# A two-layer graph attention kernel: TensorE's loop begins with dense tiles, and VectorE's last three rounds run in another order

**Trace summary.** One profiled execution on the slowest core, in us unless ns is written; L12 is line 12 of the kernel. 1 busy time (PEld: TensorE's weight loads), 2 busy tenths in 40 slices (PEclk: granted clock), 3 DMA queues, 4 the chain that ended last, 5 costly groups with the idle time before them and its releaser, 6 DMA issues.

```text
span 1714.3 us, 54301 instructions
## 1 busy us (share of the span) xinstructions
PE 1660.8 (97%) x22528; PEld 1330.5 (78%) x22528; DVE 1335.4 (78%) x1608; ACT 606.9 (35%) x913; POOL 873.9 (51%) x912
## 2 busy tenths in 40 slices
PE   7999999999999999999999999999999999999985
PEld 6887887878878788888887878788787877888864
DVE  3888787777878878888888778778778777778665
ACT  5333333333433333334443333333333333333321
POOL 2445454554544555546666545445444445455455
PEclk9999999999999999999999999999999999999998
DMA  6344444434444344364554334334433433443333
GB/s 210 81 119 125 112 122 129 120 115 118 128 127 112 115 135 118 118 174 119 165 147 114 100 101 111 102 89 110 109 92 100 115 97 100 105 107 88 91 84 88
DMA packets 126576, 197.58 MB, mean 115 GB/s; under 512 B 19344, under 2 KB 60304, under 8 KB 126352
## 3 DMA queue, kind: packets, MB, share of 16 engines
q1 hardware_dynamic: 126352, 194.14, 40.8%
HBM read 76.62 MB, written 50.33 MB: 74 GB/s over the span
## 4 chain that ended last, share of the span: by engine, by line
PE 95%; DVE 2%; issue 1%; POOL 1%; DMA 0%; ACT 0%; POOLq 0%; SPq 0%; DVEq 0%
PE ps_d L421 29%; PE ps_d L423 28%; PE ps_d L422 28%; PE ps_s L442 6%; PE ps_y L460 5%; POOL e_s L805 0%; DVE row_max L674 0%; DVE e_s L678 0%; DVE e_s L667 0%; DMA w_stage<-wqkv 0%; DMA x_res<-hidden 0%; DVE xt_l L714 0%; DVE row_sum L683 0%; DVE stats L767 0%; DVE x_res L762 0%
## 5 line engine op out<-in xcount | busy, mean ns | idle before, releaser
L421 PE MATMUL ps_d<-xt_h,wqk_l 128*128 128x512 f32 x1024 | 410.5, 401 | 9.5 <-DVE xt_l L714 9.5
L423 PE MATMUL ps_d<-xt_h,wqk_h 128*128 128x512 f32 x1024 | 408.9, 399 | 0.0
L422 PE MATMUL ps_d<-xt_l,wqk_h 128*128 128x512 f32 x1024 | 404.8, 395 | 0.0
L805 POOL TENSOR_TENSOR e_s<-e_s,row_inv 128x1024 f32<-128x1024 f32 x128 | 241.2, 1906 | 133.3 <-DVE row_inv L687 133.3
L811 POOL TENSOR_TENSOR v_s<-v_s,b_v 128x512 f32<-128x512 f32 x128 | 167.4, 1309 | 235.6 <-ACT v_s L579 235.5
L850 POOL TENSOR_TENSOR x_res<-x_res,b_p 128x512 f32<-128x512 f32 x128 | 193.5, 1514 | 139.5 <-DMA x_res<-hidden 73.4
L714 DVE TENSOR_TENSOR xt_l<-x_in,xt_h 128x512 fp32r<-128x512 f32 x128 | 172.5, 1351 | 112.8 <-ACT xt_h L562 112.4
L421 PEld LDWEIGHTS ps_d<-xt_h,wqk_l 128*128 128x128 f32 x1024 | 193.0, 189 | 57.1 <-DVE xt_l L714 9.5
L422 PEld LDWEIGHTS ps_d<-xt_l,wqk_h 128*128 128x128 f32 x1024 | 193.3, 189 | 46.8
L690 DVE STREAM_TRANSPOSE t_p<-e_s 128x512 f32<-128x512 f32 x256 | 167.1, 691 | 79.3 <-POOL e_s L805 79.2
L423 PEld LDWEIGHTS ps_d<-xt_h,wqk_h 128*128 128x128 f32 x1024 | 193.3, 189 | 45.0
(11 more groups left out here) (43 smaller groups left out, 2231.6 us busy)
## 6 DMA issues: line engine op xcount, KB each, us to landing
p_t<-t_p SPq DMA_DIRECT2D x512, 128.0 KB
x_in<-x_t SPq DMA_DIRECT2D x64, 256.0 KB, 3.1
x_res<-x SPq DMA_DIRECT2D x64, 256.0 KB, 2.8
hidden<-z_s SPq DMA_DIRECT2D x64, 256.0 KB, 2.0
hidden_t<-z_t SPq DMA_DIRECT2D x64, 256.0 KB, 2.2
x_in<-hidden_t SPq DMA_DIRECT2D x256, 64.0 KB, 2.0
x_res<-hidden SPq DMA_DIRECT2D x64, 256.0 KB, 2.7
out<-z_s SPq DMA_DIRECT2D x64, 256.0 KB, 2.1
```

What stands on the lines that cost most here:

```text
L421: nc.tensor.matmul(ps, lhs_l(t), rhs_h(t), start=(t == 0), stop=False)
L422: nc.tensor.matmul(ps, lhs_h(t), rhs_l(t), start=False, stop=False)
L423: last = nc.tensor.matmul(ps, lhs_h(t), rhs_h(t), start=False, stop=(t == KT - 1))
L805: nc.gpsimd.tensor_tensor(e, e, row_inv[b][:].unsqueeze(2).to_broadcast([P, H, NODES]), ALU.mult).then_inc(normed, 1)
```

**Timings so far.**

| what | value |
|---|---|
| median of 3 runs | 1727.17 us (1721.67 to 1727.66) |
| the profiled execution | 1716.19 us, span of the core 1714.3 us |
| TensorE matmuls busy | 1660.8 us, 97% of the span |
| VectorE / GpSimd / ScalarE busy | 78% / 51% / 35% |
| chain that ended last | TensorE 95%, VectorE 2%, issue 1%, GpSimd 1% |
| granted TensorE clock, mean | 0.993 |

**Task.**

```python
# x: 128 graphs x 64 nodes x 512, 16 heads of 32
qkv = (x @ Wqkv + bqkv).reshape(b, n, 3, h, dh)
mask = adj + jnp.eye(n, dtype=adj.dtype) > 0
scores = jnp.einsum('bhnd,bhmd->bhnm', q, k) * scale
scores = jnp.where(mask[None, None], scores, jnp.finfo(scores.dtype).min)
attn = jax.nn.softmax(scores, axis=-1)
y = jnp.einsum('bhnm,bhmd->bhnd', attn, v)
out = y.reshape(b, n, e) @ Wproj + bproj
x = _layernorm(x + out)        # layer 0, then the same with layer 1's weights
```

**Change tried.** TensorE's scores move from the head of a round to its end: the first ones stand ahead of the loop, and each round computes those that the next round used to begin with (`2 * BOTH` ahead). In the loop the order of the matmuls stays as it was, but the branch back now lies between the scores and the dense tiles. In rounds without dense tiles the scores stand ahead of the projection. VectorE in the last three rounds (`ending`) makes `y_l` ahead of the transposes, and takes the residuals and statistics one round later, between the shift and the sums of the next softmax.

```diff
@@ TensorE
             for t in range(TILES + 2, TILES + 4):
                 pe.wait_ge(v_copied, t - TILES - 1)
                 qk_tile(t, 0)
+            pe.wait_ge(masked, BOTH)
+            scores(first, BOTH)
 
             def slots(s):
                 par = 1 - (s.k // GROUP) % 2
                 tiles = NEXT_TILES[s.p // BOTH]
                 more = s.has(s.tile_pair(tiles[0]))
-                if s.has(BOTH):
-                    if s.p == GROUP - BOTH:
-                        pe.wait_ge(qk_kept, s.tiles(TILES - 1))
-                    pe.wait_ge(masked, s.count(BOTH))
-                    pe.sem_inc(passed, 1)
-                    scores(s, BOTH)
+                def later_scores():
+                    if s.has(2 * BOTH):
+                        if s.p == 0:
+                            pe.wait_ge(qk_kept, s.tiles(TILES - 1))
+                        pe.wait_ge(masked, s.count(2 * BOTH))
+                        pe.sem_inc(passed, 1)
+                        scores(s, 2 * BOTH)
 
                 if more:
...
                         values(s, plus + BOTH)
+                if not more:
+                    later_scores()
 
                 if s.k == 0:
                     pe.wait_ge(wp_low, 2 * s.layer + 2)
...
                     project(s, plus)
+                if more:
+                    later_scores()
@@ VectorE
+            def keep_yl(s):
+                dve.wait_ge(yh_kept, s.count(BOTH))
+                for i in range(BOTH):
+                    nc.vector.tensor_tensor(by_graph(y_l[i]), ps_y[:, :, i, :, :], by_graph(y_h[i]).bitcast(FP32),
+                                            ALU.subtract).then_inc(yl_kept, 1)
+
+            def residuals(s, start):
+                for plus in range(start, start + BOTH):
+                    add_residual(s, plus)
+                    moments(s, plus)
+
             def slots(s):
+                ending = not s.has(s.tile_pair(NEXT_TILES[s.p // BOTH][0]))
                 if s.has(BOTH):
                     dve.wait_ge(t_ready, s.both(1, HALVES))
                     dve.wait_ge(s_done, s.both(2))
                     shift_both(s, BOTH)
+                if ending and s.has(2 * BOTH) is False:
+                    residuals(s, -BOTH)
+                if s.has(BOTH):
                     sum_both(s, BOTH)
+                if ending:
+                    keep_yl(s)
+                if s.has(BOTH):
                     dve.wait_ge(shuffled, s.both(1, MOVES))
                     transpose_both(s, BOTH)
-                dve.wait_ge(yh_kept, s.count(BOTH))
-                for i in range(BOTH):
-                    nc.vector.tensor_tensor(by_graph(y_l[i]), ps_y[:, :, i, :, :], by_graph(y_h[i]).bitcast(FP32),
-                                            ALU.subtract).then_inc(yl_kept, 1)
+                if not ending:
+                    keep_yl(s)
...
-                for plus in range(BOTH):
-                    add_residual(s, plus)
-                    moments(s, plus)
+                if not ending or not s.has(BOTH):
+                    residuals(s, 0)
```

**Effect.** The edit cost 2.0% of the run time.

The changed kernel took 1758.9 us (median of 4 runs, 1757.2 to 1760.68), the kernel before 1725.2 us beside it: a ratio of 1.0197, 95% interval 1.0172 to 1.0222. The change made the kernel about 34 us slower. The profiled executions differ a little more, by 41.2 us (span 1755.5 us against 1714.3).

The account below looks back on a forecast made before the run. TensorE was taken to bound the kernel nearly everywhere. Gains of 19 us at back edges and 7 us at the end, 26 us off 1727.17, rounded with a little more for possibly worse edges in unprofiled runs, gave 1699 us; range 1687 to 1714.

Parts of the forecast that it names:

- The gain of 19 us at the back edges: At TensorE's ten loop back edges, nearly all of about 22 us lost there was to come back, counted as 19 us.
- the 16.9 us of "issue": TensorE's ten waits in the score matmuls, five back edges in each layer, read as instructions arriving late.
- with a dense tile after the branch the same number of instructions lasts several times as long: Behind the branch back, dense matmuls use up instructions more slowly than 128 scores, gone in 1.5 us; basis for 19 us.
- A branch bubble may return some: At the back edges, a branch bubble, now behind short matmuls, might return some of the loss; given no separate size.
- The forecast of a slower kernel: Near 1737 us: dense tiles stopped like scores, another microsecond per branch, end's gain eaten by last normalisation; slower, chance 0.03.
- The 7 us at the end: In the last rounds, early y_l gains about 4 us in each of two, scores skip a projection wait; 7 us net.
- the way that the prediction named and undercounted: At the end, later residuals make GpSimd normalise the last pair only behind the previous round's layer norm and reload; no separate size.

Follow-up runs that it names:

- The instruction added at the head of the body: The changed kernel with a hint of the branch back at the head of TensorE's loop body: 1744.52 us, ratio 1.0101 to the kernel before.

**Why the prediction was wrong.**

**Main cause.** The change put TensorE's branch back behind 128 score matmuls, which are over in 1.6 us, where 48 long dense matmuls of 0.233 us stood before. In every run compared here the first matmul behind the branch came 2.5 to 4.2 us after a block of instructions began to load, and TensorE went on meanwhile with what was already queued. In the profile before, the 48 long matmuls hid this wait wholly: the load began 2.6 to 3.4 us before the first score. After, it began only 0.7 to 1.2 us behind the last score, TensorE stood 3.7 to 4.9 us at each of ten back edges, 44.1 us in all, and the matmuls after the gaps ran at a granted clock of 0.50, in stretches of 3.4 or 6.8 us an edge, about 20 us more. The loss at back edges rose from 22.6 to 64.1 us, by as much as the profiled span rose (41.2 us); in another profile of the same old loop it was 31.0 us, which fits the 34 us between the medians. With the branch moved into the middle of the dense stretch, the order of the matmuls unchanged, the kernel took 1702.3 us instead of 1758.9; with 12 long matmuls ahead of the branch in place of 24, 1710.9 us, and each wait was then 2.9 us shorter than with none, for 2.8 us of matmuls.

**The gain of 19 us at the back edges: wrong in sign.** The prediction expected nearly all of the loss there back, since the scores would no longer stand behind the branch. It read the 16.9 us of "issue" rightly as instructions coming late, but took the visible wait for all of it. Two waits stand at each edge: the one for the branch's target, in which the branch's record lasts 3.6 to 4.1 us, hidden and so in no row of the waits, and the one for the block of instructions after it, which showed after exactly 51 or 119 scores. With the loop's head put 17 instructions ahead of a block's end, the visible wait moved to exactly 7 matmuls at all ten edges. The step that failed is "with a dense tile after the branch the same number of instructions lasts several times as long": true for the second wait, which did go, but it looked only at what follows the branch and not at what runs ahead of it.

**"A branch bubble may return some": right in kind, mis-sized.** Of the 22 us lost before, 19 were counted as gained, which left at most 3 us for a wait behind the branch at ten edges; it measured 44.1 us, and 64.1 with the slower matmuls. The forecast of a slower kernel, late instructions that stop the dense tiles, named the mechanism; at 1737 us and a chance of 0.03 it priced the wait by the visible 2 us.

**The 7 us at the end: mis-sized, 0.7 us.** The early `y_l` and the early scores worked: TensorE's wait for `y_l` fell by 11.8 us, from 14.8 to 3.0. The mixes took nearly all of that back: the last one stood 9.1 us for its probabilities, two others 2.2 us longer than before. Most of the 9.1 us is the late residuals' doing, by the way that the prediction named and undercounted: GpSimd waited 8.1 us for the late statistics, and normalised the last softmax behind the norm and the reload. With the residuals left in their place, the stretch from the last round with dense tiles to the end took 74.2 us in place of 78.6 (78.9 before), so 4.7 us of the 7 were there to be had (one run). The last rounds alone, on the loop of before, gave 0.9993 of its time (0.9965 to 1.0022).

**What stays open.** The instruction added at the head of the body shortened the ten waits only from 44.1 to 29.7 us (1744.5 us); one of two loads at each edge went, and the other still began only when the scores ended. Why it began so late is not shown, nor why a load begins no more than about 3.4 us ahead even with 48 long matmuls queued.

**What to carry to other kernels.**

In a kernel like this one, try the back edge of a long loop (here 2,875 TensorE instructions; no shorter one was tried) in the middle of the longest instructions: with 5.6 us of queued matmuls ahead of the branch and long ones behind it the waits there were 0 to 1.0 us, with 128 short ones ahead 3.7 to 4.9 us. A wait that these profiles show behind a branch is only what the queue left uncovered (with 2.8 us queued 0.9 to 2.1 us showed, where the branch's record lasted 3.7 to 4.9), so before moving a branch ask what was hiding the rest. And when one engine's work is delayed to free another, follow the engines that wait for the delayed result into the next round.

**What was not expected of the hardware.**

The cover is one for one at first and then ends: per back edge 4.4 us of wait with no dense tile queued ahead, 1.5 us with 2.8 us of matmuls ahead, still 0 to 1.0 us with 5.6 us, and up to 0.4 us with 11 us ahead in two other runs of the old loop. The place of a loop in memory alone was worth some 20 us: with the same instructions and another start of TensorE's body the gaps in the scores grew from 1.1 to 2.3 us to 2.1 to 2.9 us, the loss at back edges was 47.5 us where two profiles of the old place had 22.6 and 31.0, and the kernel before took 1745.4 us in one run. And the waits cost more than they last: behind the 4.15 us gap eleven dense matmuls ran at a granted clock of 0.50, and the stretch around both, from 157 to 176 us, had 0.82 on average.
